# Cross softmax of a decoder block on Trainium2: the mask as a matmul into the score banks, the maxima read from them, and one exponential per head

## Chip, cores and metric

The kernel runs on one Trainium2 chip, on all 8 of its cores, each core with one batch element of 512 rows and a model width of 512. The cores do not exchange data. The metric is the device time of the slowest core, in microseconds (us).

## The reference, cut to what matters

One decoder layer: causal self-attention, cross-attention over 64 context rows with a window that comes from an integer per row, and a feed-forward layer with Hadamard rotation and quantised weights. The change touches the cross-attention softmax only:

```python
scores = (einsum('bhqd,bkhd->bhqk', q_nope, k_nope) + einsum('bhqr,bkr->bhqk', q_rope, k_rope)) * scale
good   = (k_ids <= qs) & (k_ids >= qs - LOOKBACK)        # 16 heads, 64 keys, LOOKBACK = 8
scores = where(good, scores, NEG)                        # NEG = -1e30
attn   = softmax(scores, axis=-1)
out    = einsum('bhqk,bkhd->bqhd', attn, v).reshape(...) @ W_o
```

The data of the integers run to 255 while there are 64 keys, so for many rows every key is masked and the softmax is flat.

## The kernel before, in words

Every engine has a program written out by hand, in the order in which it runs; semaphores tie them together. TensorE (PE), VectorE (DVE), ScalarE (ACT) and GpSimd (POOL) each work strictly down their list, so an instruction that waits holds up all that stands behind it on its engine.

The cross-attention goes over 4 tiles of 128 query rows. A tile has 16 heads x 64 keys = 1024 scores per row, which are two PSUM banks: banks 4 and 5 for tiles 0 and 2, banks 6 and 7 for tiles 1 and 3. Per tile:

- `cross_scores` (PE): per bank six matmuls of 512 columns (a product split into high and low parts, `three_products`, L557 to L559) and eight of 128 columns (the rotary part, L590 and L591). Its banks must have been read by the softmax of two tiles before (`reader`, `take`).
- `mask_and_centre` (DVE): adds the mask tile `maskt` to the scores on the way from PSUM to the SBUF buffer `ex` (L1221), takes the maximum of each head (L1224), subtracts it (L1226). `ex` has two buffers.
- `cross_exp` (ACT): one exponential over all 1024 columns, in place in `ex` (L889).
- `denominators` (DVE, L1231 and L1233) sums and takes reciprocals, and `normalise` (POOL, L1585) multiplies.
- `cross_transposes` (PE, L602): 8 transposes of the probabilities into banks 0 and 1; `cross_evacuate` (ACT, L896) copies them out as high part, `cross_low` (DVE, L1210) makes the low part, and only then are banks 0 and 1 free for the next tile's transposes.
- `cross_out` (PE): 24 matmuls of 512 columns, then `residual2` and the layer norm statistics on DVE (L1237, L1074) and the feed-forward layer.

Between these stand other pieces of work. On PE: `rope_queries(1)` (L557 to L559 with 256 columns) between the scores of tiles 1 and 2; its results leave through `rotate_queries(1)` on DVE (L1193, L1194), four banks deep. On ACT: signs and absolute sums of the down-projection weights (`signs_and_sums(2, n)`, L853 and L859) between the exponentials. On DVE: quarters of `ternary` (L1115). The order on PE at the end of the stage is `cross_transposes(2)`, a small matmul, `cross_transposes(3)`, the transposes of the first feed-forward tile, `cross_out(2)`, and then `cross_out(3)` mixed with the front of the feed-forward layer. The order on DVE there is `denominators(2)`, `denominators(3)`, `residual2(0)`, `ffn_stats(0)`, `cross_low(2)`.

POOL builds the mask long before (L1518 to L1521). ACT copies the product `ak` (absorbed keys) out of PSUM near the start (L834), and DVE multiplies the rotary keys by their table (L1090).

Of the kernel before, what the change touches and what calls it, by code (L numbers as in the profile page):

```python
# [12 lines left out]
P = 128  # L13
F32 = mybir.dt.float32
F32R = mybir.dt.float32r
BF16 = mybir.dt.bfloat16
# [12 lines left out]
QH = QC // 2  # L29
# [49 lines left out]
kv_ps kv kr_ps kr kd kT_ps kT vT_ps vT ak_ps ak vo_ps vo  # L79
signs wabs wtot_ps wtot ternary  # L80
smax_ps smax nms nmt_ps nmt st_ps probs low_sum high_sum pv den at wo_ps x1
dq_ps qc qc_lo wqr_hi wqr_lo ak_hi ak_lo vp_hi vp_lo xr_ps xcs sc_ps masked centred xexp xden xprob pt_ps ptx ptx_lo xo_ps x2 maskt ks_ones
had_ps fsc gdiag fround fint fintT_ps fintT gate_ps up_ps sg silu hid
xt_lo low_half high_half hid_sum hid_diff had2_ps f2sc f2round f2int
f2int_tail f2intT_ps f2intT f2intT_tail down_ps y dve_step pool_step
# [3 lines left out]
def block_kernel(nc, x, seg, ctxT, wq, wk, wv, wo, wkvc, wdq, wuqT, wqr, wuk, wkr2, wkrs2, wuv, wox,  # L89
                 gateT, upT, downT, had, rope_self, rope_cross, krope, iota, ident, out):  # L90
    ctx = ExitStack()
    with ctx:
# [10 lines left out]
        def place(name, shape, dt, offset=None):  # L103
            size = {F32: 4, F32R: 4, I32: 4, BF16: 2, F8: 1}[dt]
            for n in shape[1:]:
                size *= n
            return nc.alloc_sbuf_tensor_at(name, shape, dt, offset=room(size) if offset is None else offset)
# [21 lines left out]
        iota_sb = place("iota_sb", [P, LK], F32)  # L129
        maskt = place("maskt", [P, NT, LK], F32)  # L130
        mask_lo = place("mask_lo", [P, LK], F32)
        xcur = place("xcur", [P, NT, D], F32)
        seg_i = place("seg_i", [P, NT], I32)
        seg_f = place("seg_f", [P, NT], F32)
# [208 lines left out]
        def _(pe):  # L343
# [211 lines left out]
            def three_products(to, a, a_lo, b, b_lo, start, stop=False):  # L555

                pe.matmul(to, a, b, start=start, stop=False)  # L557
                pe.matmul(to, a, b_lo, start=False, stop=False)  # L558
                return pe.matmul(to, a_lo, b, start=False, stop=stop)  # L559
# [16 lines left out]

            def cross_scores(t):
                pe.wait_ge(sems["ak_lo"], 2)
                q = slice(t * P, t * P + P)
                ql = slice((t % 2) * P, (t % 2) * P + P)  # L580
                for hb in range(2):
                    b = 4 + 2 * (t % 2) + hb
                    take(b)
                    cols = slice(512 * hb, 512 * hb + 512)
                    for k in range(2):
                        three_products(ps[:, b, :], qc[k][:, q], qc_lo[k][:, q], ak_hi[k][:, cols], ak_lo[k][:, cols], k == 0)
                    for u in range(4):
                        p = 4 * hb + u
                        pe.wait_ge(sems["xcs"], HP * (t // 2) + p + 1)
                        pe.matmul(ps[:, b, u * P:(u + 1) * P], xc[:, p, ql], kd[:, 0, :], start=False, stop=False)  # L590
                        mm = pe.matmul(ps[:, b, u * P:(u + 1) * P], xs[:, p, ql], kd[:, 1, :],  # L591
                                       start=False, stop=u == 3)
                    reader[b] = ("masked", t + 1)
                mm.then_inc(sems["sc_ps"], 1)

            def cross_transposes(t):
# [233 lines left out]
        def _(act):  # L830
            def copy_out(name, k, to, b, cols=512):

                act.wait_ge(sems[name + "_ps"], k)
                act.copy(to, ps[0:to.shape[0], b, 0:cols]).then_inc(sems[name], 1)  # L834
# [49 lines left out]
                               scale=SELF_SCALE).then_inc(sems["probs"], 1)  # L884

            def cross_exp(t):
                act.wait_ge(sems["centred"], t + 1)
                e = ex[:, t % 2, :, :].rearrange("p h k -> p (h k)")
                act.activation(e, e, ACT.Exp, scale=X_SCALE).then_inc(sems["xexp"], 1)  # L889

            def cross_evacuate(t):
                for hb in range(2):
# [80 lines left out]
                copy_out("kT", half + 1, kT[:, 8 * half:8 * half + 8, :].rearrange("p h k -> p (h k)"), half)  # L973
            for half in range(2):
                for m in range(2):
                    copy_out("ak", 2 * half + m + 1, (ak0, ak1)[m][:, 512 * half:512 * half + 512], m)
                if half:
                    high_parts(2)
                copy_out("vT", half + 1, vT[:, 8 * half:8 * half + 8, :].rearrange("p h k -> p (h k)"), half)
# [82 lines left out]
        def _(dve):  # L1062
            steps = [0]

            def step(ins):

                steps[0] += 1
                ins.then_inc(sems["dve_step"], 1)

            def settle():  # L1070
                dve.wait_ge(sems["dve_step"], steps[0])
# [13 lines left out]
            def context_keys():  # L1085

                dve.wait_ge(sems["kr_ps"], 1)
                for n in range(2):
                    for v in range(2):
                        last = dve.tensor_tensor(ktmp[:, 2 * v + n, :], ps[:, 1, n * LK:(n + 1) * LK],  # L1090
                                                 krope_sb[:, 2 * v + n, :], ALU.mult)
                last.then_inc(sems["kr"], 1)
                dve.wait_ge(sems["kr"], 1)
                dve.wait_ge(sems["kd_zero"], 1)
                for v in range(2):
                    for u in range(2):
                        q = slice(64 * u, 64 * u + 64)
                        dve.tensor_tensor(kd[q, v, q], ktmp[q, 2 * v, :], ktmp[q, 2 * v + 1, :], ALU.add
                                          ).then_inc(sems["kd"], 1)
# [110 lines left out]
                    dve.tensor_tensor(ptx_lo[t % 2][:, 4 * hb:4 * hb + 4, :].rearrange("p c q -> p (c q)"), ps[:, hb, :],  # L1210
                                      hi, ALU.subtract).then_inc(sems["ptx_lo"], 1)

            def mask_and_centre(t):
                dve.wait_ge(sems["sc_ps"], t + 1)
                if t == 0:
                    dve.wait_ge(sems["maskt"], 1)
                if t >= 2:
                    dve.wait_ge(sems["pt_ps"], 2 * (t - 1))
                b0 = 4 + 2 * (t % 2)
                e = ex[:, t % 2, :, :]  # L1220
                dve.tensor_tensor(e, ps[:, b0:b0 + 2, :].rearrange("p b (h k) -> p (b h) k", k=LK),  # L1221
                                  maskt[:, t:t + 1, :].broadcast_to([P, H, LK]), ALU.add).then_inc(sems["masked"], 1)
                dve.wait_ge(sems["masked"], t + 1)
                step(dve.tensor_reduce(xmax[:, t, :], e, AX.X, ALU.max))  # L1224
                settle()
                dve.tensor_tensor(e, e, xmax[:, t, :].unsqueeze(2).broadcast_to([P, H, LK]), ALU.subtract  # L1226
                                  ).then_inc(sems["centred"], 1)

            def denominators(t):
                dve.wait_ge(sems["xexp"], t + 1)  # L1230
# [170 lines left out]
            thresholds(1)  # L1401
            for quarter in range(2):
                ternary(1, quarter)
            mask_and_centre(0)
            ternary(1, 2)
            rotate_queries(1)
            denominators(0)
            mask_and_centre(1)
            denominators(1)
            ternary(1, 3)  # L1410
            cross_low(0)
            mask_and_centre(2)
            cross_low(1)
            mask_and_centre(3)
            denominators(2)
            denominators(3)
            residual2(0)
# [65 lines left out]
        def _(pool):  # L1483
# [33 lines left out]
            for t in range(NT):  # L1517
                pool.tensor_scalar(maskt[:, t, :], iota_sb[:, :], seg_f[:, t:t + 1], NEG, ALU.is_gt, ALU.mult)  # L1518
                step(pool.tensor_scalar(mask_lo[:, :], iota_sb[:, :], seg_8[:, t:t + 1], NEG, ALU.is_lt, ALU.mult))
                settle()  # L1520
                last = pool.tensor_tensor(maskt[:, t, :], maskt[:, t, :], mask_lo[:, :], ALU.add)  # L1521
                if t < NT - 1:
                    step(last)
                    settle()
# [151 lines left out]
```

## Time and profile before

| | us |
|---|---|
| median of 2 runs | 356.83 (355.93 and 357.72) |
| profiled execution, its own time | 359.04 |
| span of its slowest core (core 3), first to last instruction | 357.5 |
| spans of the 8 cores | 347.7 to 357.5 |

The profile shows core 3 of that one execution. The cross-attention stage from the first cross score to the end of `cross_out(3)` runs there from 198.7 to 263 us. Times in rows are us from the start of the span; a duration includes the filling and emptying of an engine's pipeline, so instructions that follow one another at once overlap by about a tenth of a microsecond, and the distance between two starts is what one costs. A matmul's step is read in the same way. PE is the matmul row, PEld the weight load that runs beside it.

### The profile page before, as it was taken

The page shows a single profiled execution, that of the slowest core. Times are in us where ns is not written, and L with a number is a line of the kernel's source. Part 1 is how long each engine was busy: PE and PEld are TensorE (multiplying, and loading weights), DVE is VectorE, ACT ScalarE, POOL GpSimd, SP SyncE. Part 2 cuts the span into 40 slices and gives each one's busy share as a digit, 9 for nine tenths or more (in the row PEclk, how much of TensorE's full clock was granted, in tenths as well). Part 3 has the DMA queues.
Part 4 walks back from the last instruction along what each step waited for, and adds up shares of the span by engine and source line. Part 5 has one row for each costly group of instructions (what it writes and reads, how often), then busy time and mean ns, then how long its engine had stood idle before and what let it go on. Part 6 is the DMA issues. An engine that isn't in the chain of part 4 may idle for free.

```text
span 357.5 us, 5066 instructions; the slowest of 8 cores (347.7 to 357.5 us)
## 1 busy us (share of the span) xinstructions
PE 315.5 (88%) x2018; PEld 229.2 (64%) x2018; DVE 266.7 (75%) x354; ACT 162.5 (45%) x198; POOL 145.9 (41%) x106
## 2 busy tenths in 40 slices
PE   5999999988398989989999999998999859778795
PEld 5988988532155423323469998987888758765472
DVE  2678003897079989975457799799979999999952
ACT  1711321222567566649718562673242432525541
POOL 2296220010000657840635694405005577959200
PEclk9888857875567688868899999999999998989989
DMA  7999997999910090302200163110000000000001
GB/s 178 298 271 240 180 200 161 122 285 317 352 58 0 6 328 24 119 1 56 90 2 0 32 205 120 52 67 0 0 3 2 3 0 2 2 0 31 0 31 59
DMA packets 17222, 34.82 MB, mean 97 GB/s; under 512 B 1872, under 2 KB 6480, under 8 KB 15920
## 3 DMA queue, kind: packets, MB, share of 16 engines
q1 hardware_dynamic: 16672, 33.46, 35.4%
q0 software_dynamic: 528, 1.05, 1.1%
q8 instruction: 16, 0.26, 0.3%
q14 instruction: 6, 0.05, 0.0%
HBM read 28.67 MB, written 1.05 MB: 83 GB/s over the span
## 4 chain that ended last, share of the span: by engine, by line
PE 51%; DVE 27%; issue 7%; DMA 6%; POOL 4%; ACT 4%; ACTq 0%; SPq 0%; DVEq 0%; POOLq 0%
PE ps L557 5%; PE ps L533 5%; PE ps L559 5%; PE ps L558 5%; DMA wst<-in_gateT 4%; PE ps L476 3%; PE ps L420 3%; PE ps L466 3%; DVE negmax L1141 3%; DVE sg L1276 2%; DVE hid_b L1299 2%; PE ps L434 2%; DVE gmax L1315 2%; PE ps L494 2%; PE ps L524 2%
## 5 line engine op out<-in xcount | busy, mean ns | idle before, releaser
L1141 DVE TENSOR_REDUCE negmax<-ps 128x2 f32<-128x1024 f32 x32 | 37.4, 1218 | 38.2 <-PE ps L476 37.7
L883 ACT ACTIVATE pt<-ps 128x1024 f32<-128x1024 f32 x32 | 31.7, 1024 | 20.2 <-PE ps L494 12.9
L1563 POOL TENSOR_TENSOR psum<-pt,pt 128x1024 f32<-128x1024 f32 x4 | 12.3, 3076 | 48.7 <-ACT pt L883 37.4
L476 PE MATMUL ps<-ks,qs 96*128 96x512 f32 x64 | 25.4, 518 | 1.0 <-DVE negmax L1141 0.9
L494 PEld LDWEIGHTS ps<-qs,ks 98*128 98x128 f32 x64 | 13.0, 232 | 20.3 <-ACT pt L883 15.5
L668 PE MATMUL ps<-had_sb,hid 128*128 128x128 f32 x128 | 19.2, 310 | 7.4 <-DVE hid L1287 3.4
L494 PE MATMUL ps<-qs,ks 98*128 98x512 f32 x64 | 24.0, 497 | 1.1 <-DVE negmax L1141 0.8
L859 ACT ACTIVATE wst<-wst 128x2048 f32<-128x2048 f32 x12 | 23.0, 1914 | 0.3
L668 PEld LDWEIGHTS ps<-had_sb,hid 128*128 128x128 f32 x128 | 17.5, 218 | 8.7 <-DVE hid L1287 3.7
L476 PEld LDWEIGHTS ps<-ks,qs 96*128 96x128 f32 x64 | 14.0, 242 | 13.6 <-DVE negmax L1141 10.8
L653 PE MATMUL ps<-fqT,gate_w 128*128 128x128 bf16 x256 | 17.8, 225 | 4.5 <-DVE sg L1276 4.4
L929 ACT ACTIVATE sgate<-sg 128x512 f32<-128x512 f32 x16 | 10.0, 631 | 24.5 <-DVE sg L1276 24.5
L507 PE MATMUL ps<-pt,vw 128*32 128x512 f32 x128 | 21.0, 734 | 0.0
L447 PE MATMUL ps<-wox_sb,vT 128*64 128x512 f32 x32 | 13.0, 905 | 7.7 <-ACT vp L834 7.0
L653 PEld LDWEIGHTS ps<-fqT,gate_w 128*128 128x128 fp8e4 x256 | 15.7, 101 | 5.9 <-issue 5.8
L1571 POOL TENSOR_TENSOR vp_lo<-vp,vp_hi 128x512 fp32r<-128x512 f32 x8 | 17.1, 2176 | 4.1 <-ACT vp_hi L1022 4.1
L653 PE MATMUL ps<-fqT,up_w 128*128 128x128 bf16 x256 | 17.8, 225 | 0.0
L1585 POOL TENSOR_TENSOR ex<-ex,xrec 128x1024 f32<-128x1024 f32 x4 | 9.5, 2391 | 18.9 <-DVE xrec L1233 18.9
L1603 POOL TENSOR_TENSOR hid_b<-hid 128x512 f32<-128x512 f32 x8 | 14.3, 1788 | 6.2 <-DVE hid L1287 5.9
L1180 DVE RECIPROCAL rcp<-ps 128x512 f32<-128x512 f32 x4 | 13.4, 3350 | 4.4 <-PE ps L524 4.4
L533 PE MATMUL ps<-wo_sb,aT 128*128 128x512 f32 x32 | 16.7, 688 | 0.0
L1614 POOL TENSOR_TENSOR hid<-hid_b 128x1024 f32<-128x1024 f32 x4 | 9.4, 2350 | 15.7 <-DVE hid_b L1299 15.7
(191 smaller groups left out, 846.0 us busy)
## 6 DMA issues: line engine op xcount, KB each, us to landing
wox_sb<-in_wox SPq DMA_DIRECT2D x8, 512.0 KB, 11.7
wst<-in_gateT SPq DMA_DIRECT2D x4, 1024.0 KB, 18.7
wst<-in_upT SPq DMA_DIRECT2D x4, 1024.0 KB, 8.1
wst<-in_downT SPq DMA_DIRECT2D x4, 1024.0 KB, 5.1
qs<-parts SPq DMA_DIRECT2D x12, 256.0 KB, 14.2
wuqT_sb<-in_wuqT SPq DMA_DIRECT2D x1, 1536.0 KB, 14.6
ks<-parts SPq DMA_DIRECT2D x6, 256.0 KB, 12.2
xcur<-in_x SPq DMA_DIRECT2D x4, 256.0 KB, 5.8
```

Of the source, the lines that this page charges most:

```text
L476: mm = pe.matmul(ps[:, b0 + u, :], qs[0:96, h + u, t * P:(t + 1) * P], ks[0:96, h // 2, :], start=True, stop=True)
L494: mm = pe.matmul(ps[:, b0 + u, :], ks[0:98, pair, kt * P:(kt + 1) * P], qs[0:98, 2 * pair + u, :], start=True, stop=True)
L507: mm = pe.matmul(ps[HD * strip:HD * (strip + 1), b, :], vw[:, kt, g * HD:(g + 1) * HD], pt[(8 * c + 2 * kt + strip // 2) % 6][:, 512 * (st ...
L533: mm = pe.matmul(ps[:, t + 2, :], aT[:, c, t * P:(t + 1) * P], wo_sb[:, c, :], start=c == 0, stop=c == KC - 1)
L557: pe.matmul(to, a, b, start=start, stop=False)
L558: pe.matmul(to, a, b_lo, start=False, stop=False)
L559: return pe.matmul(to, a_lo, b, start=False, stop=stop)
L653: mm = pe.matmul(ps[:, b, u * P:(u + 1) * P], w[:, c, f:f + P], fqT[:, t % 2, c, :], start=c == 0, stop=c == KC - 1)
L668: mm = pe.matmul(ps[:, b, u * P:(u + 1) * P], hid[t % 3][:, 4 * g + u, :], had_sb[:, 0, 0:P].bitcast(F32), start=True, stop=True)
L859: act.activation(wst[:, cols], wst[:, cols], ACT.Abs, accum_out=wabs[:, n, quarter:quarter + 1]).then_inc(sems["wabs"], 1)
L883: act.activation(pt[j % 6][:, :], ps[:, b0:b0 + 2, :].rearrange("p b q -> p (b q)"), ACT.Exp, scale=SELF_SCALE).then_inc(sems["probs"], 1)
L1141: dve.tensor_reduce(negmax[:, t, h:h + 2], ps[:, b0:b0 + 2, :], AX.X, ALU.max, negate=True).then_inc(sems["smax"], 1)
```

## The change

The scale of the scores moves from the exponential into the keys (`ak` and `kd`), and the mask becomes a bf16 tile. PE adds the mask to each score bank by a matmul with the identity as weights, the mask read once for each of 8 heads. DVE then takes the negated maxima directly from the two banks. ACT reads the banks, with one instruction for each head, because the bias (the negated maximum) is one value per row and head. The scores' banks are now read last by ACT (`xexp`), not by DVE (`masked`).

```diff
             def cross_scores(t):
                 pe.wait_ge(sems["ak_lo"], 2)
+                if t == 0:
+                    pe.wait_ge(sems["maskt"], 1)
+                    pe.wait_ge(sems["ident_b"], 1)
...
                     take(b)
                     cols = slice(512 * hb, 512 * hb + 512)
+                    pe.matmul(ps[:, b, :].rearrange("p (h k) -> p h k", k=LK), ident_b[:, :],
+                              mask_b[:, t:t + 1, :].broadcast_to([P, 8, LK]), start=True, stop=False)
                     for k in range(2):
-                        three_products(ps[:, b, :], qc[k][:, q], qc_lo[k][:, q], ak_hi[k][:, cols], ak_lo[k][:, cols], k == 0)
+                        three_products(ps[:, b, :], qc[k][:, q], qc_lo[k][:, q], ak_hi[k][:, cols], ak_lo[k][:, cols], False)
...
-                    reader[b] = ("masked", t + 1)
+                    reader[b] = ("xexp", t + 1)
...
             def cross_exp(t):
-                act.wait_ge(sems["centred"], t + 1)
-                e = ex[:, t % 2, :, :].rearrange("p h k -> p (h k)")
-                act.activation(e, e, ACT.Exp, scale=X_SCALE).then_inc(sems["xexp"], 1)
+                act.wait_ge(sems["xmaxima"], t + 1)
+                if t >= 2:
+                    act.wait_ge(sems["pt_ps"], 2 * (t - 1))
+                for h in range(H):
+                    last = act.activation(ex[:, t % 2, h, :], ps[:, 4 + 2 * (t % 2) + h // 8, h % 8 * LK:(h % 8 + 1) * LK],
+                                          ACT.Exp, bias=xmax[:, t, h:h + 1])
+                last.then_inc(sems["xexp"], 1)
...
-                    copy_out("ak", 2 * half + m + 1, (ak0, ak1)[m][:, 512 * half:512 * half + 512], m)
+                    act.wait_ge(sems["ak_ps"], 2 * half + m + 1)
+                    act.activation((ak0, ak1)[m][:, 512 * half:512 * half + 512], ps[0:QH, m, :], ACT.Copy, scale=X_SCALE
+                                   ).then_inc(sems["ak"], 1)
...
-                        last = dve.tensor_tensor(ktmp[:, 2 * v + n, :], ps[:, 1, n * LK:(n + 1) * LK],
-                                                 krope_sb[:, 2 * v + n, :], ALU.mult)
+                        last = dve.scalar_tensor_tensor(ktmp[:, 2 * v + n, :], ps[:, 1, n * LK:(n + 1) * LK], X_SCALE,
+                                                        krope_sb[:, 2 * v + n, :], ALU.mult, ALU.mult)
...
-            def mask_and_centre(t):
-                dve.wait_ge(sems["sc_ps"], t + 1)
-                if t == 0:
-                    dve.wait_ge(sems["maskt"], 1)
-                if t >= 2:
-                    dve.wait_ge(sems["pt_ps"], 2 * (t - 1))
-                b0 = 4 + 2 * (t % 2)
-                e = ex[:, t % 2, :, :]
-                dve.tensor_tensor(e, ps[:, b0:b0 + 2, :].rearrange("p b (h k) -> p (b h) k", k=LK),
-                                  maskt[:, t:t + 1, :].broadcast_to([P, H, LK]), ALU.add).then_inc(sems["masked"], 1)
-                dve.wait_ge(sems["masked"], t + 1)
-                step(dve.tensor_reduce(xmax[:, t, :], e, AX.X, ALU.max))
-                settle()
-                dve.tensor_tensor(e, e, xmax[:, t, :].unsqueeze(2).broadcast_to([P, H, LK]), ALU.subtract
-                                  ).then_inc(sems["centred"], 1)
+            def cross_maxima(t):
+                dve.wait_ge(sems["sc_ps"], t + 1)
+                b0 = 4 + 2 * (t % 2)
+                dve.tensor_reduce(xmax[:, t, :], ps[:, b0:b0 + 2, :].rearrange("p b (h k) -> p (b h) k", k=LK), AX.X, ALU.max,
+                                  negate=True).then_inc(sems["xmaxima"], 1)
...
-                last = pool.tensor_tensor(maskt[:, t, :], maskt[:, t, :], mask_lo[:, :], ALU.add)
+                last = pool.tensor_tensor(mask_b[:, t, :], maskt[:, t, :], mask_lo[:, :], ALU.add)
```

`cross_maxima(t)` stands in DVE's list where `mask_and_centre(t)` stood, and nothing else changes its place. What that makes of the lists is shown at three places, first as they are before and then as they are after; line numbers differ between the two, since lines were added.

PE at the first score bank of tile 0, before (`wabs` and `ones` are the small sum over weights ahead of it; `qc` the latent queries, `ak_hi` and `ak_lo` the absorbed keys, `kd` the rotary keys):

```order
L457 MATMUL ps<-wabs,ones 128x4 [waits xcs,wabs]
L557 MATMUL ps<-ak_hi_145,qc_137 128x512 [waits xt,ak_lo,kd]
L558 MATMUL ps<-ak_lo_147,qc_137 128x512
L559 MATMUL ps<-ak_hi_145,qc_lo_139 128x512
L557 MATMUL ps<-ak_hi_146,qc_138 128x512
```

And after:

```order
L458 MATMUL ps<-wabs,ones 128x4 [waits xcs,wabs]
L589 MATMUL ps<-mask_b,ident_b 128x512 [waits ident_b,maskt,xt,ak_lo,kd]
L558 MATMUL ps<-ak_hi_146,qc_138 128x512
L559 MATMUL ps<-ak_lo_148,qc_138 128x512
L560 MATMUL ps<-ak_hi_146,qc_lo_140 128x512
```

One matmul of 512 columns has come in ahead of each bank's six, eight in all, and the waits of the first product have gone over to the first of them.

ACT from the copies of tile 1's transposes (`ptx_134`) to those of tile 2 (`ptx_133`), before:

```order
L896 CAST ptx_134<-ps 128x512 [waits pt_ps] x2
L889 ACTIVATE ex<-ex 128x1024 [waits centred]
L853 ACTIVATE down_w<-wst 128x2048 [waits in_ffn3]
L859 ACTIVATE wst,wabs<-wst 128x2048 [waits signs]
L889 ACTIVATE ex<-ex 128x1024 [waits centred]
L896 CAST ptx_133<-ps 128x512 [waits xo_ps,pt_ps] x2
```

And after, where `ptx_135` is tile 1's and `ptx_134` tile 2's:

```order
L906 CAST ptx_135<-ps 128x512 [waits pt_ps] x2
L897 ACTIVATE ex<-ps,xmax 128x64 [waits pt_ps,xmaxima]
L897 ACTIVATE ex<-ps,xmax 128x64 x15
L859 ACTIVATE down_w<-wst 128x2048 [waits in_ffn3]
L865 ACTIVATE wst,wabs<-wst 128x2048 [waits signs]
L897 ACTIVATE ex<-ps,xmax 128x64 [waits pt_ps,xmaxima]
L897 ACTIVATE ex<-ps,xmax 128x64 x15
L906 CAST ptx_134<-ps 128x512 [waits xo_ps,pt_ps] x2
```

Each single exponential (tiles 2 and 3 here) has become sixteen, in the same place between the weight pieces.

DVE from the softmax of tile 3 to the low part of tile 2's transposes (the last row), before:

```order
L1221 TENSOR_TENSOR ex<-ps,maskt 128x1024 [waits pt_ps,sc_ps]
L1224 TENSOR_REDUCE xmax<-ex 128x16 [waits masked]
L1226 TENSOR_TENSOR ex<-ex,xmax 128x1024 [waits dve_step]
L1231 TENSOR_REDUCE xsum<-ex 128x16 [waits xexp]
L1233 RECIPROCAL xrec<-xsum 128x16 [waits dve_step]
L1231 TENSOR_REDUCE xsum<-ex 128x16 [waits xexp]
L1233 RECIPROCAL xrec<-xsum 128x16 [waits dve_step]
L1237 TENSOR_TENSOR xcur<-ps,xcur 128x512 [waits xo_ps]
L1074 BN_STATS stats<-xcur 128x6 [waits x2]
L1076 BN_AGGR mv<-stats 128x2 [waits dve_step]
L1210 TENSOR_TENSOR ptx_lo_135<-ps,ptx_133 128x512 [waits xo_ps,ptx]
```

And after:

```order
L1228 TENSOR_REDUCE xmax<-ps 128x16 [waits sc_ps]
L1233 TENSOR_REDUCE xsum<-ex 128x16 [waits xexp]
L1235 RECIPROCAL xrec<-xsum 128x16 [waits dve_step]
L1233 TENSOR_REDUCE xsum<-ex 128x16 [waits xexp]
L1235 RECIPROCAL xrec<-xsum 128x16 [waits dve_step]
L1239 TENSOR_TENSOR xcur<-ps,xcur 128x512 [waits xo_ps]
L1086 BN_STATS stats<-xcur 128x6 [waits x2]
L1088 BN_AGGR mv<-stats 128x2 [waits dve_step]
L1222 TENSOR_TENSOR ptx_lo_136<-ps,ptx_134 128x512 [waits xo_ps,ptx]
```

Two of the three passes over 1024 columns are gone, and the sums of tiles 2 and 3 stand ahead of the low part as they did.

## Rows read from the trace of the kernel before

**Rows 1.** The page: shares of the span of the chain that ended last.

```profile
PE 51%; DVE 27%; issue 7%; DMA 6%; POOL 4%; ACT 4%; ACTq 0%; SPq 0%; DVEq 0%; POOLq 0%
```

**Rows 2.** Busy time of each engine in three stretches, by windows.

```profile
core 3: us, PE busy (x) PEld busy (x) DVE busy (x) ACT busy (x) POOL busy (x), PEclk, DMA share, GB/s
...
212.00:218.00 6.00, 5.33 (x46) 5.12 (x45) 6.00 (x12) 5.16 (x6) 4.84 (x3) 1.00 0.42 124
...
244.00:263.00 19.00, 18.06 (x95) 14.79 (x94) 16.35 (x36) 6.42 (x12) 3.53 (x7) 1.00 0.00 1
263.00:290.00 27.00, 24.31 (x357) 22.48 (x356) 26.17 (x43) 10.35 (x19) 12.29 (x9) 1.00 0.01 2
```

**Rows 3.** PE timeline, 214 to 216 us: start, duration, instruction, idle time before.

```profile
214.21 0.28 PE L559 MATMUL ps<-qc,wqr_lo 96*128 96x256 f32 x1
215.16 0.39 PE L557 MATMUL ps<-qc,wqr_hi 96*128 96x256 f32 x1 [0.68 <-DVE xs L1194]
```

**Rows 4.** PE timeline, first score bank of tile 0.

```profile
198.70 0.48 PE L557 MATMUL ps<-ak_hi,qc 96*128 96x512 f32 x1
199.02 0.39 PE L558 MATMUL ps<-ak_lo,qc 96*128 96x512 f32 x1
199.24 0.40 PE L559 MATMUL ps<-ak_hi,qc_lo 96*128 96x512 f32 x1
```

**Rows 5.** DVE groups of 183 to 267 us by form: busy us, mean ns.

```profile
L1226 DVE TENSOR_TENSOR ex<-ex,xmax 128x1024 f32<-128x1024 f32 x4 | 6.0, 1491 | 0.1
...
L1221 DVE TENSOR_TENSOR ex<-ps,maskt 128x1024 f32<-128x1024 f32 x4 | 4.8, 1198 | 0.0
```

**Rows 6.** ACT groups by form (mean ns before the second bar), then ACT timeline rows.

```profile
L939 ACT ACTIVATE fv<-ps,f2s 128x1024 f32<-128x1024 f32 x8 | 8.5, 1111 | 13.6 <-DVE f2s L1331 13.6
...
L834 ACT COPY vp<-ps 128x512 f32<-128x512 f32 x8 | 4.6, 584 | 10.6 <-PE ps L447 10.6
...
L834 ACT COPY kvT<-ps 128x64 f32<-128x64 f32 x1 | 0.2, 213 | 3.5 <-PE ps L402 3.5
...
279.97 0.25 ACT L919 COPY gsc<-ps 128x128 f32<-128x128 f32 x1
280.12 0.59 ACT L920 COPY fqT<-ps 128x512 bf16<-128x512 bf16 x1
...
307.29 2.12 ACT L939 ACTIVATE fv<-ps,f2s 128x1024 f32<-128x1024 f32 x2 [5.35 <-DVE f2s L1331]
```

**Rows 7.** ACT timeline, tiles 1 to 3, 232 to 241 us.

```profile
232.33 1.08 ACT L896 CAST ptx<-ps 128x512 fp32r<-128x512 f32 x2 [1.69 <-PE ps L602]
235.15 1.06 ACT L889 ACTIVATE ex<-ex 128x1024 f32<-128x1024 f32 x1 [1.74 <-DVE ex L1226]
...
239.99 1.06 ACT L889 ACTIVATE ex<-ex 128x1024 f32<-128x1024 f32 x1
```

**Rows 8.** DVE timeline: tile 0's and tile 3's sum, a low part, a residual.

```profile
219.67 1.20 DVE L1231 TENSOR_REDUCE xsum<-ex 128x16 f32<-128x1024 f32 x1
...
241.29 1.16 DVE L1231 TENSOR_REDUCE xsum<-ex 128x16 f32<-128x1024 f32 x1
...
244.87 1.29 DVE L1210 TENSOR_TENSOR ptx_lo<-ps,ptx 128x512 fp32r<-128x512 f32 x2 [0.64 <-ACT ptx L896]
...
263.15 0.69 DVE L1237 TENSOR_TENSOR xcur<-ps,xcur 128x512 f32<-128x512 f32 x1 [1.09 <-PE ps L559]
```

**Rows 9.** PE timeline: tile 3's first score, transposes of tiles 2 and 3.

```profile
225.25 0.47 PE L557 MATMUL ps<-ak_hi,qc 96*128 96x512 f32 x1
...
243.62 1.03 PE L602 MATMUL ps<-ident_f,ex 128*128 128x128 f32 x8
...
245.71 1.16 PE L602 MATMUL ps<-ident_f,ex 128*128 128x128 f32 x8 [0.94 <-DVE ptx_lo L1210]
```

**Rows 10.** PE after a gap: timeline row; a window (us, busy, clock, DMA).

```profile
338.28 3.11 PE L668 MATMUL ps<-had_sb,hid 128*128 128x128 f32 x17 [2.58 <-DVE hid L1309]
...
340.00:344.00 4.00, 4.00 (x30) 0.67 0.17 66
```

More of the change, by code:

```diff
@@ L81 @@
 smax_ps smax nms nmt_ps nmt st_ps probs low_sum high_sum pv den at wo_ps x1
-dq_ps qc qc_lo wqr_hi wqr_lo ak_hi ak_lo vp_hi vp_lo xr_ps xcs sc_ps masked centred xexp xden xprob pt_ps ptx ptx_lo xo_ps x2 maskt ks_ones
+dq_ps qc qc_lo wqr_hi wqr_lo ak_hi ak_lo vp_hi vp_lo xr_ps xcs sc_ps xmaxima xexp xden xprob pt_ps ptx ptx_lo xo_ps x2 maskt ks_ones
 had_ps fsc gdiag fround fint fintT_ps fintT gate_ps up_ps sg silu hid
@@ L131, in block_kernel @@
         mask_lo = place("mask_lo", [P, LK], F32)
+        mask_b = place("mask_b", [P, NT, LK], BF16)
         xcur = place("xcur", [P, NT, D], F32)
@@ L1403, in _ @@
                 ternary(1, quarter)
-            mask_and_centre(0)
+            cross_maxima(0)
             ternary(1, 2)
@@ L1407, in _ @@
             denominators(0)
-            mask_and_centre(1)
+            cross_maxima(1)
             denominators(1)
@@ L1411, in _ @@
             cross_low(0)
-            mask_and_centre(2)
+            cross_maxima(2)
             cross_low(1)
-            mask_and_centre(3)
+            cross_maxima(3)
             denominators(2)
```

## The prediction

> **What bounds the kernel now.** I read the page's chain first: PE holds 51% of it and DVE 27% [rows 1]. The stretches by windows then say which engine it is in the cross-attention. From 212 to 218 us DVE is busy all 6.00 us while PE loses 0.67; from 244 to 263 PE is busy 18.06 of 19 us and DVE 16.35; and from 263, in the feed-forward layer, DVE is busy 26.17 of 27 us [rows 2]. So PE bounds the cross-attention almost without a gap, and the feed-forward layer after it is bound by DVE. The hand-over is seen at 263.15: DVE had been idle 1.09 us, waiting for PE's last output product [rows 8]. The later layer therefore starts when PE ends; DVE work saved earlier is not carried over, because DVE's list has a fixed order and nothing of the next layer can be drawn ahead of that point. What counts is how much later or earlier PE reaches the end of `cross_out(3)`. PE waits for others twice on the way: 0.68 us at 215.16 for DVE's rotated queries, and 0.94 us at 245.71, where tile 3's transposes wait for the low part of tile 2's [rows 3, 9].
>
> **What the change removes.** On DVE, four mask additions of 1.198 us and four subtractions of 1.491 us, 10.8 us in all [rows 5]; the reduction stays and reads PSUM. By the argument above this is worth only the PE waits that it ends. The wait at 215.16 is one of them: DVE came late to the query rotations since tile 0's softmax and a weight quarter stood ahead of them. With about 2.7 us less ahead of them, and PE itself later by two tiles of mask products, DVE is ready first. Between 214.21 and 215.16 PE made no start for 0.95 us, of which 0.68 were idle [rows 3]; I take 0.8 as the gain. The wait at 245.71 does not go: it is a loop of transposes, ACT's copy, DVE's low part and transposes again, through two banks.
>
> **What it adds on PE.** Eight matmuls of 512 columns. An ordinary step of that width is 0.22 us (199.02 to 199.24). But the first product of a bank takes 0.32 to the next start (198.70 to 199.02) [rows 4], and the mask product may take over that extra tenth, so the bounds are 0.12 and 0.22. Below nothing it can't be: an instruction is added on an engine that works in order. I take 0.2, nearer the plain step: +1.6 us, and against the 0.8 gained PE reaches tile 2's transposes, which were at 243.62 [rows 9], 0.8 us later.
>
> **What it adds on ACT.** Each exponential over 1024 columns (1.06 us, [rows 7]) becomes sixteen over 64 columns from PSUM, each with an operand per row. No such row exists. The nearest is a pair that also reads PSUM with an operand per row: two of 1024 columns take 2.12 us, one alone 1.11 [rows 6], so the step is 1.01 us. The slope per column follows from two copies out of PSUM, 584 ns for 512 columns and 213 for 64: 371/448 = 0.83 ns [rows 6]. So 960 columns fewer are 0.80 us, which leaves a step of 0.21. Sixteen steps and an end of 0.1 make 3.46 us per tile. From below: a copy without such an operand is followed 0.15 us later by the next start at 128 columns (279.97 to 280.12), so 0.10 at 64, or 1.7 us per tile. From above: no overlap at all, 1.11 - 0.80 = 0.31, or 4.96 us. I take 3.46, from the only row with both properties.
>
> A rule of the Trainium skill speaks against the change here. "ScalarE: Activation LUTs" (What ACT_TABLE_LOAD costs) has about 280 ns plus 0.833 ns per column for an instruction whose bias is a per-partition pointer, with 93 ns overlap between neighbours. That is a step of 0.24 us and about 3.9 us per tile; by it the sum below would end at +3.9 us instead of +3.0 before the clock. For the pair of 1024 columns the rule gives 1.04 us where the trace has 1.01, so the measurement decides.
>
> **Where the longer exponentials show.** For tiles 0 and 1 they fit. Tile 1: without the lag that PE felt, DVE's rotations end about 0.8 us before the old start of tile 0's sum, 219.67 [rows 8], so near 218.9; that sum and the maxima, 1.2 us each, and what stands between them bring it to 221.6 by my estimate, and the exponentials end at 225.05. Tile 3's first score, at 225.25 before [rows 9], writes banks that they read no longer; PE comes there 0.4 us later (six mask products are 1.2, less 0.8). So about 0.6 us is left.
>
> For tiles 2 and 3 it doesn't fit. ACT's list is: tile 1's copies, tile 2's exponentials, a weight piece, tile 3's exponentials, tile 2's copies. The copies of tile 1 end at 233.41 [rows 7], now 0.8 later, 234.2. There the exponentials had waited 1.74 us for DVE's subtraction, until 235.15; that wait goes, as tile 2's maxima are ready, and is the gain on this path. From 235.15 to 239.99 is 4.84 us, of which the weight piece is 4.84 - 1.06 = 3.78. The path is then 234.2 + 3.46 + 3.78 + 3.46 = 244.9 us. Before, tile 3's sum on DVE began at 241.29 [rows 8]; it now begins 3.65 us later. Behind it in DVE's list are the residual, the statistics and tile 2's low part, which DVE was free to take 0.64 us before it did, at 244.23 [rows 8]. It comes at 244.23 + 3.65 = 247.9, 3.0 us later than its 244.87, and PE's transposes of tile 3 with it: 245.71 + 3.0 = 248.7 [rows 9]. PE, 0.8 us late at tile 2's transposes, swallows that delay in a gap of about 3.1 us instead of 0.94. Everything from there to 263 is PE at work, then DVE, so the end moves by 3.0 us.
>
> **The clock.** The granted clock is 1.00, the 2.4 GHz level, in all of [rows 2]. After a gap of 2.58 us in the last stage, PE worked at a mean of 0.67 over the 4 us from 340, which loses 4 x 0.33 = 1.3 us [rows 10]. The new gap is about as long, and the work after it is PE-bound. It may fall or not: 0 to 1.3, and I take half, 0.6.
>
> **Edits costed at nothing.** The scale on `ak` and the rotary keys changes the kind of four instructions on ACT and four on DVE, not their size; the bf16 mask is written where the other one was, in the first stage of the kernel, long before its use. What hides them is the slack of ACT, DVE and POOL there; without it I put each at a tenth of a microsecond, an estimate from the size of the step above.
>
> **The sum.** +1.6 - 0.8 on PE, replaced by +3.0 from the path over ACT and DVE, and +0.6 of clock: +3.6 us. On the profiled execution's 359.04 that is 362.6. The runs shown have a median of 356.83, so I forecast 360.4.
>
> **The rivals.**
>
> *The exponentials overlap well.* With e the time of a tile's sixteen, the delay is 3.0 + 2(e - 3.46), and PE's own 0.8 takes over below e = 2.36, a step of 0.14 us. For it: small copies step by 0.15 at 128 columns [rows 6]. Against it: the pair with an operand per row. Time: 0.0 (0.12 per mask product) to +0.9, so 356.8 to 357.7.
>
> *The exponentials don't overlap.* At 0.31 each e is 4.96: +6.0, and tile 3's scores stand 0.9 us for their banks too, +6.9, with the clock up to +8.2. Time 363.7 to 365. For it: the row of one alone; against it: each pair of ACT rows overlaps.
>
> *It becomes faster* (the other side). PE's wait at 215.16 goes for its whole 0.95 us, the mask products hide at 0.12, and tile 2's low part, no longer behind a crowded DVE, also ends the 0.94 us at 245.71: +1.0 - 0.95 - 0.94 = -0.9, 355.9. It decides only if the exponentials step under 0.14 us; for it speaks that DVE is busy all of 212 to 218, against it that ACT's copy, not DVE, released that low part [rows 8].
>
> **How the numbers follow.** The forecast's path has 0.58, the well overlapping exponentials 0.2, those without overlap 0.1, faster 0.12. The first with its clock reaches from +2 to +4.5. The range goes from 356.2, which keeps most of the well overlapping case, to 364.5, in the case without overlap. A measurement of this kernel tells about 2%, or 7.1 us: below it lie the forecast and both small cases; slower by more needs no overlap and the clock at its worst (0.06), faster by more has no mechanism (0.02).
>
> **What would show it.** In the profile after: no PE wait for DVE near 215; a step between exponentials near 0.21 us; DVE idle before tile 3's sum, released by ACT; a PE gap of about 3 us before tile 3's transposes; perhaps a clock below 1.00 behind it. I am wrong if the step is under 0.14 us, if tile 3's sum starts before 243 us, or if the feed-forward layer does not start later with PE.

## The result and the profile after

The changed kernel takes 360.13 us (median of 18 runs, 358.66 to 361.88) against 356.51 us of the kernel before (17 runs beside it): ratio 1.010, 95% interval 1.0083 to 1.0118. It is 3.6 us slower, and the forecast was 3.6 us slower. This ratio and the ones further down compare only executions outside the chip's second, slower state, so they can differ from the quotient of the medians.

The page's chain still ends with PE first and DVE second; ACT's share of it is 5%, where it had been 4% [rows 1]:

```profile
PE 49%; DVE 27%; issue 8%; DMA 5%; ACT 5%; POOL 3%; ACTq 0%; SPq 0%; DVEq 0%; POOLq 0%
```

The cross-attention stage is best measured from the start of its first cross product on PE to the start of the last residual on DVE. Before, these stand at 198.70 [rows 4] and 263.15 [rows 8]: 64.45 us. After, in the timelines of PE and DVE:

```profile
196.62 0.38 PE L589 MATMUL ps<-mask_b,ident_b 128*128 128x512 bf16 x1
...
265.11 0.69 DVE L1239 TENSOR_TENSOR xcur<-ps,xcur 128x512 f32<-128x512 f32 x1 [1.09 <-PE ps L560]
```

That is 68.49 us, 4.04 more. The residual waits 1.09 us for PE in both, so PE still sets the start of the next layer. Read across the 8 cores of each profile, the stage was 64.41 to 64.46 us before and 67.25 to 68.81 after (median 68.48). What lies ahead of the stage and behind it differs by several us between cores and executions, so the stage shows an edit better than the total does.

The wait at the rotations [rows 3] is gone: PE starts a matmul there every 0.12 us without a gap, and DVE now waits for PE. The row is DVE's timeline, the bracket the idle time ahead and what ended it:

```profile
211.17 0.42 DVE L1205 TENSOR_TENSOR xc<-ps,ropex_sb 128x256 f32<-128x256 f32 x1 [2.31 <-PE ps L560]
```

The exponentials of tiles 2 and 3 are seen in ACT's timeline, which answers to [rows 7]:

```profile
230.96 1.08 ACT L906 CAST ptx<-ps 128x512 fp32r<-128x512 f32 x2 [3.46 <-PE ps L608]
231.91 3.40 ACT L897 ACTIVATE ex<-ps,xmax 128x64 f32<-128x64 f32 x16
235.06 2.05 ACT L859 ACTIVATE down_w<-wst 128x2048 fp8e4<-128x2048 f32 x1
237.14 1.92 ACT L865 ACTIVATE wst<-wst 128x2048 f32<-128x2048 f32 x1
...
239.05 3.36 ACT L897 ACTIVATE ex<-ps,xmax 128x64 f32<-128x64 f32 x16
```

ACT does not stop between the copies and the last exponential: it is the path. The group of all 64, by form, gives a mean of 364 ns for one, and 13.5 us busy for the four sixteens:

```profile
L897 ACT ACTIVATE ex<-ps,xmax 128x64 f32<-128x64 f32 x64 | 13.5, 364 | 1.2 <-DVE xmax L1228 1.2
```

DVE's timeline shows where that is felt, and answers to [rows 8]. Tile 3's sum waits 5.60 us for ACT, and everything behind it in the list waits with it:

```profile
242.44 1.22 DVE L1233 TENSOR_REDUCE xsum<-ex 128x16 f32<-128x1024 f32 x1 [5.60 <-ACT ex L897]
243.70 0.25 DVE L1235 RECIPROCAL xrec<-xsum 128x16 f32<-128x16 f32 x1
243.87 0.63 DVE L1239 TENSOR_TENSOR xcur<-ps,xcur 128x512 f32<-128x512 f32 x1
244.53 0.69 DVE L1086 BATCH_NORM_STATS2 stats<-xcur 128x6 f32<-128x512 f32 x1
245.26 0.18 DVE L1088 BATCH_NORM_AGGREGATE mv<-stats 128x2 f32<-128x6 f32 x1
245.36 1.27 DVE L1222 TENSOR_TENSOR ptx_lo<-ps,ptx 128x512 fp32r<-128x512 f32 x2
```

PE's timeline, which answers to [rows 9], has the gap of 2.78 us ahead of tile 3's transposes (0.94 before), and matmuls behind it that start 0.43 us apart instead of 0.22:

```profile
242.24 1.03 PE L608 MATMUL ps<-ident_f,ex 128*128 128x128 f32 x8
243.11 0.28 PE L458 MATMUL ps<-wabs,ones 128*128 128x4 f32 x2
246.18 1.62 PE L608 MATMUL ps<-ident_f,ex 128*128 128x128 f32 x8 [2.78 <-DVE ptx_lo L1222]
...
248.87 0.63 PE L559 MATMUL ps<-vp_lo,ptx 128*128 128x512 f32 x1
249.30 0.63 PE L560 MATMUL ps<-vp_hi,ptx_lo 128*128 128x512 f32 x1
```

By windows (stretch, us, PE busy and count, granted clock, DMA share, GB/s) the clock, which before was 1.00 from 198.70 to 263.15 us, falls in and behind the gap (a value between the 1.2 and the 2.4 GHz level is a mean over the stretch):

```profile
244.00:248.00 4.00, 1.82 (x10) 0.82 0.00 0
248.00:252.00 4.00, 4.00 (x17) 0.75 0.00 0
252.00:256.00 4.00, 4.00 (x19) 1.00 0.00 0
```

### The profile page after: what moved, and what is told of

It reads as the page before. It is cut to its first block, busy times and chain, and to the rows that moved or that the text cites. A ratio compares the mean times of both kernels' runs of the same rounds, so it can differ in the third digit from the quotient of the medians.

```text
span 357.8 us, 5134 instructions; the slowest of 8 cores (351.4 to 357.8 us)
## 1 busy us (share of the span) xinstructions
PE 312.8 (87%) x2026; PEld 227.9 (64%) x2026; DVE 256.2 (72%) x346; ACT 171.8 (48%) x258; POOL 147.2 (41%) x106
## 4 chain that ended last, share of the span: by engine, by line
PE 49%; DVE 27%; issue 8%; DMA 5%; ACT 5%; POOL 3%; ACTq 0%; SPq 0%; DVEq 0%; POOLq 0%
PE ps L534 5%; PE ps L558 4%; PE ps L560 4%; PE ps L559 4%; DMA wst<-in_gateT 4%; PE ps L421 3%; PE ps L477 3%; PE ps L467 3%; DVE negmax L1153 3%; DVE sg L1278 2%; DVE hid_b L1301 2%; DVE gmax L1317 2%; PE ps L435 2%; PE ps L597 2%; PE ps L596 2%
## 5 line engine op out<-in xcount | busy, mean ns | idle before, releaser
L1565 POOL TENSOR_TENSOR psum<-pt,pt 128x1024 f32<-128x1024 f32 x4 | 14.2, 3558 | 49.1 <-ACT pt L889 38.4
L477 PE MATMUL ps<-ks,qs 96*128 96x512 f32 x64 | 23.8, 491 | 1.2 <-DVE negmax L1153 1.2
L674 PE MATMUL ps<-had_sb,hid 128*128 128x128 f32 x128 | 16.4, 280 | 7.9 <-DVE hid L1289 2.7
L659 PE MATMUL ps<-fqT,gate_w 128*128 128x128 bf16 x256 | 18.6, 230 | 4.5 <-DVE sg L1278 4.4
L674 PEld LDWEIGHTS ps<-had_sb,hid 128*128 128x128 f32 x128 | 15.0, 192 | 9.4 <-ACT fv L949 3.1
L477 PEld LDWEIGHTS ps<-ks,qs 96*128 96x128 f32 x64 | 12.9, 225 | 12.4 <-DVE negmax L1153 9.0
L448 PE MATMUL ps<-wox_sb,vT 128*64 128x512 f32 x32 | 11.6, 813 | 8.9 <-ACT vp L840 8.8
L1573 POOL TENSOR_TENSOR vp_lo<-vp,vp_hi 128x512 fp32r<-128x512 f32 x8 | 16.1, 2050 | 4.2 <-ACT vp_hi L1034 4.2
L659 PEld LDWEIGHTS ps<-fqT,up_w 128*128 128x128 fp8e4 x256 | 16.0, 102 | 0.0
```

The lines of the kernel that those rows point to most:

```text
L477: mm = pe.matmul(ps[:, b0 + u, :], qs[0:96, h + u, t * P:(t + 1) * P], ks[0:96, h // 2, :], start=True, stop=True)
L659: mm = pe.matmul(ps[:, b, u * P:(u + 1) * P], w[:, c, f:f + P], fqT[:, t % 2, c, :], start=c == 0, stop=c == KC - 1)
L674: mm = pe.matmul(ps[:, b, u * P:(u + 1) * P], hid[t % 3][:, 4 * g + u, :], had_sb[:, 0, 0:P].bitcast(F32), start=True, stop=True)
L1573: pool.tensor_tensor(to, whole, hi.bitcast(F32), ALU.subtract).then_inc(sems[name + "_lo"], 1)
```

## The experiments

Theory A: the sixteen exponentials lengthen a path from tile 1's transposes on PE over ACT's list and DVE's list to the low part of tile 2, and PE waits for that; the gap lets the clock fall; PE's own extra work is a small part. Rival B: the mask products are the whole cost. Further rivals stand in the expectations.

The experiments ran on two chips, chip 3 (e1 to e4, e9, e10) and chip 1 (e5 to e8). Their profiles show a higher clock ahead of the stage (0.91 to 1.00 by core from 120 to 180 us, against 0.79 to 0.82 in the two profiles above), their kernels before take 353 to 354 us, and their totals scatter more. So the table gives the stage as well: start, end and length in the profile's slowest core, median of the length over the 8 cores, and PE's wait ahead of tile 3's transposes. All are in us; a ratio of e1 to e10 is against the kernel before on the same chip.

| run | first product, last residual | stage | 8 cores, median | PE wait | ratio to before, 95% interval |
|---|---|---|---|---|---|
| before | 198.70, 263.15 | 64.45 | 64.45 | 0.94 | |
| after | 196.62, 265.11 | 68.49 | 68.48 | 2.78 | 1.010 (1.0083 to 1.0118) |
| e1, exponentials first | 191.38, 256.51 | 65.13 | 65.13 | 0.94 | 0.998 (0.9924 to 1.0036) |
| e2, no mask | 190.68, 257.59 | 66.91 | 66.95 | 2.81 | no interval; medians 354.57 (4 runs) and 353.35 |
| e3, one exponential | 190.51, 255.66 | 65.15 | 65.13 | 0.94 | 1.0004 (0.996 to 1.0048) |
| e4, mask alone | 193.41, 258.54 | 65.13 | 65.13 | 0.94 | 1.0022 (0.9964 to 1.0081) |
| e5, idle matmuls in the gap | 194.38, 261.64 | 67.26 | 67.25 | 0.44 | 1.0067 (1.0012 to 1.0122) |
| e6, row maximum | 190.78, 254.26 | 63.48 | 63.49 | 0.94 | 0.9869 (0.9818 to 0.992) |
| e7, row maximum, transposes moved | 192.01, 254.29 | 62.28 | 62.30 | none | 0.9795 (0.9723 to 0.9867) |
| e8, changed kernel again | 194.13, 263.88 | 69.75 | 68.37 | 2.81 | 1.0072 (1.004 to 1.0105) |
| e9, kernel before again | 191.13, 255.55 | 64.42 | 64.43 | 0.94 | 1.0087 (1.0029 to 1.0145) |
| e10, e7 again | 191.81, 254.08 | 62.27 | 62.29 | none | 0.997 (0.9914 to 1.0026) |

**e1, tile 3's exponentials ahead of the last weight piece.**

```diff
             cross_exp(2)
-            signs_and_sums(2, 3)
             cross_exp(3)
+            signs_and_sums(2, 3)
```

> The changed kernel with one thing in another order on ACT: tile 3's exponentials ahead of the last weight piece (signs and sums, 3.8 us) instead of behind it. Theory A (the longer exponentials delay tile 3's sum on DVE, and through the two banks PE): tile 3's sum starts about 3.9 us earlier, PE's wait before tile 3's transposes falls from 2.8 to about 0.95 us, the clock stays at 1.00 there, and the time falls from 360.1 to about 357.4 us. Rival B (the eight mask products and PE's own work are the whole cost): time stays within 0.5 us of 360.1.

The stage fell by 3.35 us to 65.13, with all sixteen exponentials and all mask products in place. Tile 3's sum starts 42.03 us after the first product (233.41 less 191.38), 3.79 earlier than in the changed kernel; 3.9 was expected. In ACT's timeline the two sixteens follow each other, and PE's gap is that of before:

```profile
226.68 6.69 ACT L897 ACTIVATE ex<-ps,xmax 128x64 f32<-128x64 f32 x32
233.00 2.17 ACT L859 ACTIVATE down_w<-wst 128x2048 fp8e4<-128x2048 f32 x1
```
```profile
239.09 1.16 PE L608 MATMUL ps<-ident_f,ex 128*128 128x128 f32 x8 [0.94 <-DVE ptx_lo L1222]
```

So the exponentials' length costs the stage nothing by itself; it costs because the weight piece and tile 3's exponentials stand in a row between PE and DVE. Rival B is out.

**e2, without the mask products.** This kernel leaves out the mask.

```diff
-                    pe.matmul(ps[:, b, :].rearrange("p (h k) -> p h k", k=LK), ident_b[:, :],
-                              mask_b[:, t:t + 1, :].broadcast_to([P, 8, LK]), start=True, stop=False)
                     for k in range(2):
-                        three_products(ps[:, b, :], qc[k][:, q], qc_lo[k][:, q], ak_hi[k][:, cols], ak_lo[k][:, cols], False)
+                        three_products(ps[:, b, :], qc[k][:, q], qc_lo[k][:, q], ak_hi[k][:, cols], ak_lo[k][:, cols], k == 0)
```

> The changed kernel without the eight mask products; the mask is left out, so every key counts. Theory A: the path over ACT starts where PE ends tile 1's transposes, so it moves earlier with PE, by 8 x 0.21 = 1.7 us, and PE's wait before tile 3's transposes stays near 2.8 us: about 358.4 us. Rival B (mask products are the whole cost): 356.5 us, as the kernel before. Rival C (the path over ACT does not start from PE): PE's wait grows to about 4.5 us and the time stays at 360.

The stage fell by 1.53 us in the median of the cores (68.48 to 66.95; 1.7 was expected), and PE's wait stayed:

```profile
238.64 1.62 PE L606 MATMUL ps<-ident_f,ex 128*128 128x128 f32 x8 [2.81 <-DVE ptx_lo L1220]
```

The path over ACT begins with PE's end of tile 1's transposes, so it moves with PE. Rival C is out. The price of one product: tile 0's transposes start 24.83 us (215.51 less 190.68) after the first product here and 26.04 in the changed kernel (222.66 less 196.62), with six mask products between: 0.20 us each.

**e3, one exponential.** ACT does one instruction of 1024 columns per tile, with head 0's negated maximum for all heads.

```diff
-                for h in range(H):
-                    last = act.activation(ex[:, t % 2, h, :], ps[:, 4 + 2 * (t % 2) + h // 8, h % 8 * LK:(h % 8 + 1) * LK],
-                                          ACT.Exp, bias=xmax[:, t, h:h + 1])
-                last.then_inc(sems["xexp"], 1)
+                b0 = 4 + 2 * (t % 2)
+                act.activation(ex[:, t % 2, :, :].rearrange("p h k -> p (h k)"), ps[:, b0:b0 + 2, :].rearrange("p b q -> p (b q)"),
+                               ACT.Exp, bias=xmax[:, t, 0:1]).then_inc(sems["xexp"], 1)
```

> The changed kernel with one exponential of 1024 columns per tile, its bias the negated maximum of head 0 for all heads (the other maxima are not used). Theory A: an exponential takes about 1.1 us instead of 3.4, PE's wait before tile 3's transposes is 0.95 us again, only the mask products (+1.7) less the wait at the rotations (-0.8) remain: about 357.4 us. Rival B (mask products are the whole cost): 360.

The stage is 65.13 us, as in e1. The exponential costs 1110 ns (mean by form), just what the pair with an operand per row had [rows 6]:

```profile
L897 ACT ACTIVATE ex<-ps,xmax 128x1024 f32<-128x1024 f32 x4 | 4.4, 1110 | 1.7 <-DVE xmax L1227 1.7
```

**e4, the mask alone.** PE adds the mask; DVE takes the maxima from the banks and subtracts them into the buffer, and ACT does one exponential in place.

```diff
...
+                e = ex[:, t % 2, :, :].rearrange("p h k -> p (h k)")
+                act.activation(e, e, ACT.Exp).then_inc(sems["xexp"], 1)
...
+                scores = ps[:, b0:b0 + 2, :].rearrange("p b (h k) -> p (b h) k", k=LK)
+                step(dve.tensor_reduce(xmax[:, t, :], scores, AX.X, ALU.max))
+                settle()
+                dve.tensor_tensor(ex[:, t % 2, :, :], scores, xmax[:, t, :].unsqueeze(2).broadcast_to([P, H, LK]), ALU.subtract
+                                  ).then_inc(sems["centred"], 1)
```

> The mask added by PE as in the changed kernel, but the maxima subtracted by DVE (from the banks into the buffer) and one exponential over 1024 columns in place, as before. Theory A: mask products +1.7 us, the wait at the rotations (0.8) gone, no other wait new: about 357.4 us, and 0.95 us of PE wait before tile 3's transposes. Rival B: 360 us.

65.13 us once more. The three kernels e1, e3 and e4 have in common the mask products and a DVE that is in time at the rotations, and so all show the PE part of the change alone: +0.68 us. In the totals 0.68 us can't be told from nothing.

**e5, the clock.** Ten matmuls of no use keep PE busy in the gap.

```diff
             sum_weights(2)
+            warm_up(10, 4)
             cross_transposes(3)
```

> The changed kernel with ten idle matmuls (f32, 128 columns, 2.2 us at the 2.4 GHz level) on PE in the gap before tile 3's transposes, into a free bank. Theory A (a part of the loss is the clock that falls in the gap): the clock stays at 1.00 from 244 to 253 us of the span, tile 3's transposes start as late as in the changed kernel, and the stage from the first cross product to the last residual falls from 68.5 to about 67.0 us. Rival (the work behind the gap is late for another reason): the clock is 1.00 and the stage stays at 68.5; or the idle matmuls themselves push the transposes later.

Tile 3's transposes start 49.57 us after the first product, as late as in the changed kernel (246.18 less 196.62 is 49.56), but the clock stays up and the stage is 67.25 us, 1.23 less (67.0 was expected). The windows here are to be held against the three of the changed kernel above:

```profile
241.03 2.48 PE L371 MATMUL ps<-ones 128*128 128x128 f32 x20
243.95 1.17 PE L608 MATMUL ps<-ident_f,ex 128*128 128x128 f32 x8 [0.44 <-DVE ptx_lo L1223]
```
```profile
242.00:246.00 4.00, 3.49 (x28) 1.00 0.00 0
246.00:250.00 4.00, 4.00 (x19) 1.00 0.00 0
```

So the clock is 1.23 us of the loss in the median. It takes part or not by core: in the changed kernel the stage is 67.25 and 67.29 us on two cores, where it stays at 1.00 through the gap, 68.2 to 68.8 on six, and in e8 69.75 on one. The totals of e5 and e8 (1.0067 and 1.0072) don't tell the two kernels apart. The Trainium skill states in "TensorE: Matmul & The Clock Gate" (Part 1: The HAM clock gate) that the throttled state is the default, and activity is what lifts it; the trace agrees, with a mean of 0.75 behind the gap and 1.00 where the gap is filled.

**e8, the changed kernel on the chip of e5 to e7.**

> The changed kernel unaltered, on the chip of the three runs beside it. Theory A: the stage takes 68.5 us again, tile 3's transposes come after a PE wait of 2.8 us, and the time is 1.010 of before. Rival (the first profile was an accident of the clock): the stage is under 67 us.

PE's wait and the path are the same; only the clock behind the gap differs by core, and the stage runs from 67.24 (three cores stay at 1.00) to 69.75 us. The first profile was no accident. The ratio is 1.0072, and the 1.010 expected lies inside its interval.

**e6 and e7, one maximum per row, the shortest stage.** The softmax of a head is the same, in exact arithmetic, for any value that is subtracted from its row. So one maximum per row over all heads does as bias, the exponential can stay one instruction, the subtraction goes, and PE needs no mask product. (A head whose scores all lie far below the row's maximum would get exponentials too small to hold; what the kernel does on such data no run here shows.) The scale moves into the keys as in the changed kernel; that part of the edit is left out:

```diff
-                step(dve.tensor_reduce(xmax[:, t, :], e, AX.X, ALU.max))
-                settle()
-                dve.tensor_tensor(e, e, xmax[:, t, :].unsqueeze(2).broadcast_to([P, H, LK]), ALU.subtract
-                                  ).then_inc(sems["centred"], 1)
+                dve.tensor_reduce(xmax[:, t, 0:1], e.rearrange("p h k -> p (h k)"), AX.X, ALU.max, negate=True
+                                  ).then_inc(sems["centred"], 1)
...
-                act.activation(e, e, ACT.Exp, scale=X_SCALE).then_inc(sems["xexp"], 1)
+                act.activation(e, e, ACT.Exp, bias=xmax[:, t, 0:1]).then_inc(sems["xexp"], 1)
...
```

> The kernel before with one maximum per row over all 16 heads instead of one per head, as bias of the single exponential over 1024 columns; the mask stays an addition on DVE, the subtraction goes, and the scale moves into the keys as in the changed kernel. Theory A: PE has nothing added, the wait at the rotations (0.8 us) goes, PE's wait before tile 3's transposes stays at 0.95: the stage is 63.6 us against 64.45 of before, the time 0.998 of it. Rival (DVE's passes cost nothing at the rotations): the stage stays at 64.4.

The stage is 63.49 us, 0.96 under before: the lost time at the rotations was a little more than the 0.85 expected. e7 also puts tile 2's transposes between the halves of tile 1's output products, so that the two banks are free again when tile 3 needs them:

```diff
-            cross_out(1)
+            cross_out(1, range(4))
             cross_transposes(2)
+            cross_out(1, range(4, HP))
```

> As the row-maximum kernel, and on PE tile 2's transposes stand between the two halves of tile 1's output products. Theory A: the loop through the two banks is covered by the second half, so PE's 0.95 us before tile 3's transposes go too: the stage is about 62.7 us, the time 0.995 of before. Rival: tile 2's probabilities are not ready there, and PE waits ahead of its transposes instead: 63.6 us or more.

The stage is 62.30 us, 2.15 under before, and shorter than the 62.7 expected. PE does not wait at this place:

```profile
233.21 1.03 PE L602 MATMUL ps<-ident_f,ex 128*128 128x128 f32 x8
...
236.86 0.28 PE L457 MATMUL ps<-wabs,ones 128*128 128x4 f32 x2
237.00 1.07 PE L602 MATMUL ps<-ident_f,ex 128*128 128x128 f32 x8
```

The first totals, 0.9869 and 0.9795, promise more than the stage can give: 0.96 and 2.15 us are 0.3% and 0.6%. They rest on 4 and 3 runs. So the comparison itself was tried.

> The kernel before, unaltered, timed against itself beside the run that follows. Theory A: the ratio is 1 within its interval, the stage takes 64.45 us on all cores, and what comes ahead of the stage differs between cores and runs by several us with the granted clock. If the ratio leaves 1 by over 0.5%, the comparisons on such a chip are that uncertain, and the row-maximum kernels' gain beyond their stage is of that kind.

> The row-maximum kernel with tile 2's transposes between the halves of tile 1's output products, again. Theory A (the gain is the stage's 2.15 us): ratio 0.994. Rival (the 0.9795 of its first comparison holds, so something ahead of the stage is faster as well): 0.98 to 0.985, and the time up to the first cross score is shorter than that of the kernel before beside it by over 2 us in the median of the cores.

The kernel before against itself gave 1.0087, with an interval that leaves out 1, and e7 again gave 0.997 (0.994 was expected). So on chip 3 one comparison of totals was off by 0.9%, beyond its interval. The extra gain of e6 and e7, 1.0% and 1.4% on chip 1, is of that order, and e10 doesn't repeat it; nor is its rival borne out, since the stage starts only 0.8 us earlier in e10 than in e9 (186.95 and 187.75 us, medians of the cores). Why the first totals were so low stays open. What is shown is the stage, 2.15 us shorter in both profiles of e7 on all cores; that the total follows by 0.6% fits but isn't shown.

## Why the prediction held, and which terms were off

- **PE bounds the stage, and its end starts the next layer.** Shown: the last residual waits 1.09 us for PE before and after, and DVE's 10.8 us of removed work bought only the wait at the rotations.
- **The wait at the rotations.** Forecast -0.8 us. Tile 0's transposes start 25.76 us after the first product before (224.46 less 198.70) and 24.83 in e2, where the same products stand between: -0.93. The term was a little small: against an ordinary step of 0.12 us, the gap of 0.95 [rows 3] cost 0.83, and the first matmul behind it took 0.23 to the next start, 0.11 more.
- **Mask products.** Forecast 0.2 each, 1.6; e2 shows 0.20. Together with the wait, PE is 0.70 us late at tile 2's transposes (45.62 us after the first product, 44.92 before); the forecast was 0.8.
- **The exponentials.** Forecast 3.46 us per tile. From the first start to the next instruction's start it is 3.15 (231.91 to 235.06), so the step is 0.20 us, not 0.21, and the end overlaps too. The estimate by the rule of the Trainium skill ("ScalarE: Activation LUTs", What ACT_TABLE_LOAD costs) was 0.24; the trace does not agree at 64 columns. For tiles 0 and 1 the sixteen fit, as forecast: tile 1's end at 222.71, and tile 3's first mask product starts at 223.53 without a wait. The rival without overlap is out: one takes 364 ns, but they start 0.20 us apart.
- **The path over ACT and DVE.** Forecast +3.65 us at tile 3's sum and +3.0 at tile 3's transposes. Counted from the first product, the sum comes at 45.82 us (42.59 before), +3.23, and the transposes at 49.56 (47.01 before), +2.55. The term was 0.45 too large: I let each of ACT's instructions begin where the one before ended, though they overlap by about a tenth of a microsecond, and had tile 1's copies 0.1 too late. e1 shows that it is this path. One sign that I had named for being wrong came, by its letter: tile 3's sum starts at 242.44, before 243 us. But the stage began 2.08 us earlier in that profile, and laid on the old start the sum is at 244.52; the sign should have been counted from the first product.
- **The clock.** Forecast +0.6, as half of a range up to 1.3. e5 shows 1.23 in the median, from 0 to 2.5 by core (67.25 to 69.75). The term was half of what it is, and the range too low at its end. The row it came from [rows 10] was only the stretch from 340 us; the one ahead of it, 336 to 340, has a clock of 0.90, another 0.4 us, and all the slow work there lost 1.6 (last section).
- **The sum.** 2.55 for the path and 1.23 for the clock are 3.8 of the stage's 4.04 us; e5, with the clock at 1.00, shows the other 0.25 behind tile 3's transposes (67.26 less 49.57 is 17.69 us, before 64.45 less 47.01 is 17.44). The prediction has no term for it. Core 7 of the changed kernel, where the clock stays at 1.00, shows it in the timelines of POOL, DVE and PE:

```profile
243.28 1.90 POOL L1587 TENSOR_TENSOR ex<-ex,xrec 128x1024 f32<-128x1024 f32 x1 [5.20 <-DVE xrec L1235]
...
245.45 0.57 POOL L1499 TENSOR_TENSOR rstd<-vare,mhalf 128x1 f32<-128x1 f32 x1
...
246.06 0.55 DVE L1094 TENSOR_SCALAR xn<-xcur,mv,rstd 128x512 f32<-128x512 f32 x1 [0.17 <-POOL rstd L1499]
...
246.66 0.66 PE L362 MATMUL ps<-ident_f,xn 128*128 128x128 f32 x4
```

POOL's `normalise` of tile 3 waits for the late sum and stands ahead of `rstd` (the first feed-forward tile's layer norm) in POOL's list; DVE waits for `rstd` to make `xn`, and PE's next matmuls transpose `xn`. They start 1.23 us after tile 3's transposes (245.43), just behind `xn`; before it was 1.00 (246.71 less 245.71), and in e1 it is 1.00 again. So the late sum reaches PE a second time, over POOL, and the path costs 2.80 us in all.

The stage moved by 4.04 us and the total by 3.6, with an interval from 3.0 to 4.2. The path at 3.0 was 0.2 too large as a whole and the clock 0.6 too small, so that the forecast meets the total to a tenth is in part luck.

- **The other rivals.** "The exponentials overlap well" needed a step under 0.14 us; it is 0.20. "It becomes faster" failed at the low part of tile 2, as e3 and e4 show: with a short exponential and an idle DVE the 0.94 us wait stays, for it is the loop through the two banks. Of what was tried, only another order on PE removes it (e7).

## What to carry to other kernels

When work moves from a busy engine to one with idle time, look in that engine's list for what stands between two hand-overs, not at its busy share: here 3.4 us instead of 1.1 per tile would have cost nothing had the weight piece stood behind them. The gap of 2.8 us on PE cost more than its length: behind it came 0 to 2.5 us of clock, by core. And before a reduction is made finer to fit an operand, ask whether a coarser one is enough: one maximum per row served all 16 heads on this data.

## What the runs showed of the hardware that was not expected

- Sixteen exponentials of 64 columns from PSUM start 0.20 us apart while one takes 364 ns; nearly half of an instruction's time lies beside its neighbours. A weight piece behind them took 2.02 to 2.17 us for its first instruction, where it had been 1.89 to 1.92 behind an exponential over 1024 columns; why isn't known.
- From the last residual to the end of the span, the same instructions take about 92.7 or about 94.4 us, by core and execution (in e6 92.6 to 92.8 on all cores); in the profiles shown core 3 had 94.35 before (357.5 less 263.15) and 92.69 after (357.8 less 265.11). The clock behind a gap of 2.58 us in the last stage makes the difference there: the same 24 matmul records take 4.38 us to the next start before (338.28 to 342.66), with the clock down [rows 10], and 2.75 after (340.23 to 342.98), at 1.00. That hides 1.7 of the 4.04 us in a comparison of two spans. PE's timeline, before and then after:

```profile
338.28 4.54 PE L668 MATMUL ps<-had_sb,hid 128*128 128x128 f32 x24 [2.58 <-DVE hid L1309]
```
```profile
340.23 2.92 PE L674 MATMUL ps<-had_sb,hid 128*128 128x128 f32 x24 [2.58 <-DVE hid L1311]
```

- A kernel compared with itself over 12 and 23 runs gave 1.0087 on chip 3 (e9), where the time ahead of the stage ran from 181 to 192 us over the cores of one profile, while the stage was 64.42 to 64.46 us on all of them.
